# GpSimd weighs heads 0, 1, 4, 5 in place of 0, 2, 4, 6, and every engine's order is cut anew

## The chip, the cores and the metric

The kernel runs on one core of a Trainium2 chip. The metric is the device time of one execution in microseconds; lower is better. The engines are TensorE (PE, matmuls), VectorE (DVE), ScalarE (ACT), GpSimd (POOL) and SyncE (SP, which issues the DMAs). Each works through its own instructions in order and waits on semaphores.

## The reference

Two graph attention layers over 32 graphs of 256 nodes with 256 features, in float32. The first has one head and a 0/1 adjacency:

```python
feat_proj = x @ W_fc + b_fc
logits = q + swapaxes(k, 2, 1)          # q, k: projections of feat_proj to one number
masked = logits + (1 - adj) * -1e9
masked = where(masked >= 0, masked, 0.01 * masked)
x1 = softmax(masked) @ feat_proj + x
```

The second has 8 heads of 32 features; the adjacency enters as a factor under the exponential:

```python
scores = Q K^T / sqrt(32) + a_i + c_j + b_g + log(adj + 1e-9)
out = softmax(scores) @ V + x1
```

## The kernel before

All 32 graphs go through one software pipeline. `over_graphs(step)` runs `step(k)` for k from 0 to 38 on every engine, and a step calls the stages of several graphs: `project0(k - 1, 0)` is the stage project0 of graph k - 1. Most buffers exist twice (`k % 2`). No scheduler is at work: each engine's order is what its `step` function says, written out by hand, and semaphores tie the engines together. A stage's place in its engine's list therefore decides what it waits behind.

The stages of one graph, in the order of the data:

- Layer 0: `load_x`, `x_high` and `x_low` split x into two float32r parts (ScalarE, GpSimd); `project0` (TensorE, bank F, two halves of six matmuls); `fp_high`, `fp_low`; `key_row` transposes the keys; `penalize` and `mask` add the adjacency's penalty and take the maximum; `leak`, `shift_0`, `exp0` (ScalarE); `reciprocal0` (VectorE), `normalize` (GpSimd), `transpose_p0` (TensorE, bank X, four transposes), `p0T_high`, `p0T_low`, `combine0` (two halves of six matmuls), `add_x` gives x1T.
- Layer 1, projections: `x1_high`, `x1_low`; `keys`, `queries`, `node_values` (bank F, twelve matmuls each), split by ScalarE and VectorE into high and low parts; SP's `stack(k, r)` copies them with three DMAs for each quadrant r of 0 to 3 into `stacks` (quadrant r serves heads r and r + 4). `c_row`, `copy_c` and `stack_c` add the rows of c; `split_c` is GpSimd's part of it.
- Layer 1, shifts: `scores(k, h)` (TensorE, two matmuls into the one bank S, after VectorE's `largest(k, h - 1)` has read the head before); when `largest` has all eight, GpSimd's `shift` (four small instructions), `shift_row` (two transposes), `copy_shift` and SP's `stack_shift` put the shifts into the stack.
- Layer 1, shifted scores: `scores_t(k, h)` (two matmuls) writes bank T0 for even h and T1 for odd h. `exp(k, h)` takes the exponential. For a head of `POOL_HEADS` it writes to pT in SBUF and GpSimd's `weigh` multiplies there by wT = adj + 1e-9 (`add_eps`), so the bank is free after the exponential. For the others it writes back into the bank, and VectorE's `weigh` multiplies from there into pT, so the bank is free after the multiply (`t_free`). With POOL_HEADS = (0, 2, 4, 6) all of T0's heads are GpSimd's and all of T1's are VectorE's.
- Layer 1, sums: `denominators(k, g, j)` and `weigh_values(k, g, j)` for head groups g (heads 0 to 3, 4 to 7) and halves j of the nodes are four 32-column matmuls each, in banks D and O. They wait for the multiplies of all heads of their group. `log_d`, `reciprocal_d` (ScalarE), `divide` (VectorE), `add_bv` and `add_x1` (GpSimd, L351 and L388), `store`.

The weights of layer 1 are prepared by `prepare1` on ScalarE (six instructions, L433 to L439) and VectorE (three, L609) at the start of step 2.

pT has one copy only: the exponentials and multiplies of a group wait until D and O of the graph before have been made from it.

Of the kernel before, what the change touches and what calls it, by code (L numbers as in the profile page):

```python
# [20 lines left out]
POOL_HEADS = (0, 2, 4, 6)  # L21
# [8 lines left out]
def build(nc, xT, adj, adjT, W_fc, b_fc, w_q, b_q, w_k, b_k, W_q, b_q1, W_k, b_k1, W_v, b_v, w_g, b_g, outT):  # L30
    ctx = ExitStack()
    with ctx:
# [134 lines left out]
        def _(sp):  # L167
# [90 lines left out]
            def step(k):  # L258
# [27 lines left out]
        def _(pool):  # L286
# [103 lines left out]
            def step(k):  # L390
                if k == 0:
                    prepare()
                if has(k - 2):
                    normalize(k - 2)
                if has(k - 1):
                    penalize(k - 1)
                    add_bfc(k - 1)
                if has(k - 5):
                    add_eps(k - 5)
                if has(k - 6):  # L400
                    add_x1(k - 6)
                if has(k - 4):
                    add_bv(k - 4)
                if has(k - 5):
                    weigh(k - 5, 0)
                    weigh(k - 5, 2)
                if has(k - 3):
                    split_c(k - 3)
                if has(k - 5):
                    weigh(k - 5, 4)  # L410
                if has(k - 2):
                    x1_low(k - 2)
                if has(k - 5):
                    weigh(k - 5, 6)
                if has(k - 4):
                    shift(k - 4)
                if has(k):
                    x_low(k)
            over_graphs(step)

        @block.scalar
        def _(act):
# [121 lines left out]
            def step(k):  # L544
# [4 lines left out]
                if has(k - 2):  # L549
                    shift_0(k - 2)  # L550
                    exp0(k - 2)
                if has(k - 3):
                    q_high(k - 3)
                if has(k - 5):
                    copy_shift(k - 5)
                if has(k - 3):
                    k_high(k - 3)
                if has(k - 6):
                    log_d(k - 6)
                    reciprocal_d(k - 6)  # L560
                if has(k - 2):
                    p0T_high(k - 2)
                if has(k - 5):
                    exp(k - 5, 0)
                    exp(k - 5, 1)
                if has(k - 3):
                    copy_v(k - 3)
                if has(k - 5):
                    exp(k - 5, 2)
                    exp(k - 5, 3)  # L570
                if has(k):
                    x_high(k)
                if has(k - 5):
                    exp(k - 5, 4)
                    exp(k - 5, 5)
                if has(k - 2):
# [5 lines left out]
                if has(k - 5):  # L582
                    exp(k - 5, 6)
                    exp(k - 5, 7)
                if has(k - 1):
                    leak(k - 1)
            over_graphs(step)

        @block.vector
        def _(dve):  # L590
# [111 lines left out]
            def step(k):  # L702
# [4 lines left out]
                if has(k - 2):  # L707
                    add_q(k - 2)
                if has(k - 6):
                    weigh(k - 6, 7)  # L710
                if has(k - 2):
                    reciprocal0(k - 2)
                if has(k - 4):
                    largest(k - 4, 0)
                if has(k - 3):
                    q_low(k - 3)
                    k_low(k - 3)
                if has(k - 6):
                    divide(k - 6)
# [303 lines left out]
```

## Time and profile before

| | |
|---|---|
| median of 3 runs | 591.2 us (588.49 to 592.67) |
| the profiled execution | 589.38 us |
| its span, first to last instruction | 587.6 us |
| TensorE busy | 537.0 us (91%), granted clock 0.991 on average |
| GpSimd, VectorE, ScalarE busy | 460.6, 427.0, 406.4 us |
| DMA | 87.42 MB, mean 149 GB/s |

A profile is one execution. Times count from the span's start. The granted clock is that of TensorE, as a share of 2.4 GHz. A row's "us" is from its first start to its last end, where rows are merged (x24: 24 instructions); matmuls overlap, so the time from start to start is less than a duration. The chain of waits goes back from the last instruction, at each step to what released it; in it a row's time is that by which the chain moved on.

### The profile page before, as it was taken

Reading aid. Unit: us, or ns where it says so; the run is one execution under the profiler, and the core shown is the slowest. Engines: PE = TensorE matmul, PEld = TensorE weight load, DVE = VectorE, ACT = ScalarE, POOL = GpSimd, SP = SyncE. Lnnn points to the kernel's source line nnn. Section 1 sums busy time; section 2 is a strip of 40 time slices with the busy share of each in tenths; the row PEclk is TensorE's granted clock in tenths of the full one; section 3 lists DMA queues with packets and bytes.
Section 4 is the critical chain, followed back from the end, with each engine's and each line's share of the span. In section 5 each row is a group of like instructions: output and inputs, shape, how many; then the busy total and the mean of one; then the engine's idle time right before and its main releaser. Section 6 shows DMA issues by size and latency. Waiting matters only on the chain.

```text
span 587.6 us, 15734 instructions
## 1 busy us (share of the span) xinstructions
PE 537.0 (91%) x5312; PEld 450.7 (77%) x5312; DVE 427.0 (73%) x912; ACT 406.4 (69%) x904; POOL 460.6 (78%) x683
## 2 busy tenths in 40 slices
PE   1288899999999999999999999999999999999774
PEld 1176888888888888878888888888888888886442
DVE  1236778887888888878888878878887887886542
ACT  1445767778767877777777778777777777775333
POOL 8235788888889888888888898888887899866445
PEclk9999999999999999999999999999999999999879
DMA  6126657656656666756666665676666666546601
GB/s 170 51 56 173 152 133 183 163 153 171 165 152 166 173 156 166 182 144 171 169 165 161 168 166 151 173 179 171 154 155 165 161 172 155 133 125 147 148 19 36
DMA packets 70335, 87.42 MB, mean 149 GB/s; under 512 B 10480, under 2 KB 45680, under 8 KB 70256
## 3 DMA queue, kind: packets, MB, share of 16 engines
q1 hardware_dynamic: 70256, 86.42, 57.8%
q8 instruction: 43, 0.70, 0.5%
q14 instruction: 36, 0.29, 0.2%
HBM read 26.62 MB, written 8.39 MB: 60 GB/s over the span
## 4 chain that ended last, share of the span: by engine, by line
PE 78%; SPq 6%; POOL 4%; issue 4%; DVE 3%; DMA 3%; ACT 2%; POOLq 0%; DVEq 0%; ACTq 0%
PE F L763 27%; PE S L860 11%; PE T L892 10%; PE O L916 8%; PE D L903 8%; PE X L763 8%; SPq L231 5%; PE X L797 3%; DMA stacks<-shift_rows 2%; DVE top L685 1%; POOL stacks L295 1%; PE X L787 1%; PE X L847 1%; PE X L872 1%; POOL pT L383 1%
## 5 line engine op out<-in xcount | busy, mean ns | idle before, releaser
L685 DVE TENSOR_REDUCE top<-S 128x2 f32<-128x512 f32 x256 | 177.1, 692 | 60.2 <-PE S L860 54.4
L383 POOL TENSOR_TENSOR pT<-pT,wT 128x512 f32<-128x512 f32 x128 | 164.3, 1293 | 7.5 <-ACT pT L531 4.2
L860 PE MATMUL S<-stacks 98*128 98x256 f32 x512 | 113.1, 302 | 3.1 <-DVE top L685 2.8
L531 ACT ACTIVATE T<-T 128x512 f32<-128x512 f32 x128 | 75.1, 587 | 46.3 <-PE T L892 46.2
L892 PE MATMUL T<-stacks 100*128 100x256 f32 x512 | 96.3, 290 | 8.2 <-DMA stacks<-shift_rows 4.0
L531 ACT ACTIVATE pT<-T 128x512 f32<-128x512 f32 x128 | 76.1, 595 | 38.6 <-PE T L892 38.5
L693 DVE TENSOR_TENSOR pT<-T,wT 128x512 f32<-128x512 f32 x128 | 87.9, 687 | 8.8 <-ACT T L531 5.3
L860 PEld LDWEIGHTS S<-stacks 98*128 98x128 f32 x512 | 78.8, 191 | 19.8 <-issue 15.2
L892 PEld LDWEIGHTS T<-stacks 100*128 100x128 f32 x512 | 74.2, 189 | 12.2 <-DVE pT L693 5.6
L903 PE MATMUL D<-pT,ones 128*32 128x256 f32 x1024 | 71.0, 396 | 0.9 <-DVE pT L693 0.9
L916 PE MATMUL O<-pT,V 128*32 128x256 f32 x1024 | 68.9, 387 | 0.0
L388 POOL TENSOR_TENSOR y_out<-y_out,x1b 128x512 f32<-128x512 f32 x32 | 41.2, 1287 | 22.2 <-DVE y_out L700 20.0
L916 PEld LDWEIGHTS O<-pT,V 128*32 128x32 f32 x1024 | 30.7, 111 | 24.3 <-POOL pT L383 6.0
L340 POOL TENSOR_TENSOR x_lo<-x1T,x_hi 128x512 fp32r<-128x512 f32 x32 | 41.0, 1283 | 10.0 <-ACT x_hi L487 9.1
L903 PEld LDWEIGHTS D<-pT,ones 128*32 128x32 f32 x1024 | 30.8, 112 | 23.6 <-issue 2.3
L763 PE MATMUL F<-w_hi,x_hi 128*128 128x258 f32 x128 | 37.3, 291 | 12.2 <-POOL x_lo L304 12.2
L304 POOL TENSOR_TENSOR x_lo<-x_in,x_hi 128x512 fp32r<-128x512 f32 x32 | 40.9, 1279 | 2.1 <-ACT x_hi L446 2.1
L700 DVE TENSOR_TENSOR y_out<-O,recD 128x512 f32<-128x512 f32 x32 | 22.1, 692 | 27.9 <-PE O L916 27.9
L457 ACT ACTIVATE leaky<-masked,qk 128x256 f32<-128x256 f32 x64 | 29.1, 503 | 17.0 <-DVE top L631 17.0
L335 POOL TENSOR_SCALAR p0n<-p,rec 128x256 f32<-128x256 f32 x64 | 30.1, 481 | 13.3 <-DVE rec L643 13.3
L763 PE MATMUL X<-pT_hi,fp_hi 128*128 128x256 f32 x128 | 36.5, 285 | 1.4 <-DVE pT_lo L647 1.4
L368 POOL TENSOR_TENSOR top1a<-top,ac 128x16 f32<-128x16 f32 x32 | 6.9, 217 | 39.3 <-DVE top L685 39.3
(98 smaller groups left out, 1510.7 us busy)
## 6 DMA issues: line engine op xcount, KB each, us to landing
stacks<-parts SPq DMA_DIRECT2D x384, 128.0 KB, 2.4
x_in<-in_x SPq DMA_DIRECT2D x32, 256.0 KB, 3.2
adj_nat<-in_adj SPq DMA_DIRECT2D x32, 256.0 KB, 2.9
adj_tr<-in_adj_T SPq DMA_DIRECT2D x32, 256.0 KB, 3.0
out<-y_out SPq DMA_DIRECT2D x32, 256.0 KB, 2.8
stacks<-c_rows SPq DMA_DIRECT2D x32, 16.0 KB
stacks<-shift_rows SPq DMA_DIRECT2D x32, 16.0 KB
w<-in_L_gnn_W_fc SPq DMA_DIRECT2D x1, 256.0 KB, 2.8
```

Source lines behind the costliest of these rows:

```text
L304: nc.gpsimd.tensor_tensor(x_lo[k % 2][:, :, :], x_in[k % 2][:, :, :], x_hi[k % 2][:, :, :].bitcast(F32), ALU.subtract).then_inc(xlo_sb, 1)
L340: nc.gpsimd.tensor_tensor(x1_lo[k % 2][:, :, :], x1T[k % 2][:, :, :], x1_hi[k % 2][:, :, :].bitcast(F32), ALU.subtract).then_inc(x1lo_sb, 1)
L383: nc.gpsimd.tensor_tensor(pT[:, h, :, :], pT[:, h, :, :], wT[k % 2][:, :, :], ALU.mult).then_inc(pooled_sb, 1)
L388: nc.gpsimd.tensor_tensor(y_out[k % 2][:, :, :], y_out[k % 2][:, :, :], x1b[k % 2][:, :, :], ALU.add).then_inc(yout_sb, 1)
L531: nc.scalar.activation(dst, halves(T[h % 2][:, :]), ACT.Exp).then_inc(e_sb, 1)
L685: nc.vector.tensor_reduce(top1[k % 2][:, :, column:column + 1], halves(S[:, :]), AX.X, ALU.max).then_inc(top1_sb, 1)
L693: nc.vector.tensor_tensor(pT[:, h, :, :], halves(T[h % 2][:, :]), wT[k % 2][:, :, :], ALU.mult).then_inc(vectored_sb, 1)
L763: op = pe.matmul(dst, l[:, c, t0], r[:, c, t1], start=(n == 0), stop=(n == len(terms) - 1))
L860: op = pe.matmul(halves(S[:, :])[:, t, :], stacks[k % 2][0:SHIFT_ROW, 0, r, g, P * t:P * t + P], stacks[k % 2][0:SHIFT_ROW, 1, r, g, :], s ...
L892: op = pe.matmul(halves(T[h % 2][:, :])[:, j, :], stacks[k % 2][0:ROWS, 1, r, g, P * j:P * j + P], stacks[k % 2][0:ROWS, 0, r, g, :], star ...
L903: op = pe.matmul(halves(D[:, :])[HD * r:HD * r + HD, g, :], ones[:, :], pT[:, 4 * g + r, j, :], start=(j == 0), stop=(j == NT - 1), tile_p ...
L916: op = pe.matmul(halves(O[:, :])[HD * r:HD * r + HD, g, :], V[k % 3][:, j, HD * h:HD * h + HD], pT[:, h, j, :], start=(j == 0), stop=(j == ...
```

## The change

POOL_HEADS becomes (0, 1, 4, 5): in each of the banks T0 and T1 two heads are GpSimd's and two VectorE's. The five `step` functions are written in another order and cut at another place: what was late in step k - 1 and what was early in step k stand in one step now. No stage is added or removed, and no stage's body is changed.

```diff
-POOL_HEADS = (0, 2, 4, 6)
+POOL_HEADS = (0, 1, 4, 5)
```

SP, where the three pieces of quadrant 1 go ahead of the c rows, and quadrant 0 right ahead of them:

```diff
                 if has(k):
                     load_x(k)
-                if has(k - 4):
-                    stack_c(k - 4)
-                    stack(k - 4, 1)
-                    stack(k - 4, 2)
-                if has(k - 5):
-                    stack_shift(k - 5)
-                if has(k - 4):
-                    stack(k - 4, 3)
+                if has(k - 2):
+                    load_adjT(k - 2)
+                if has(k - 3):
+                    stack(k - 3, 0)
+                    stack(k - 3, 1)
+                    stack_c(k - 3)
+                    stack(k - 3, 2)
+                if has(k - 4):
+                    stack_shift(k - 4)
+                if has(k - 3):
+                    stack(k - 3, 3)
                 if has(k):
                     load_adj(k)
-                if has(k - 4):
-                    load_adjT(k - 4)
-                if has(k - 3):
-                    stack(k - 3, 0)
```

VectorE, the new order from the start of a step (the old one is told by the kernel above):

```diff
+                if has(k - 4):
+                    largest(k - 4, 5)
...
+                    add_x(k - 2)
...
+                    largest(k - 4, 6)
...
+                    weigh(k - 5, 6)
...
+                    make_qk(k - 1)
+                    fp_low(k - 1)
...
+                    largest(k - 4, 7)
...
+                    mask(k - 1)
+                    add_q(k - 1)
...
+                    weigh(k - 5, 7)
...
+                    largest(k - 3, 0)
...
+                    k_low(k - 2)
...
+                    reciprocal0(k - 1)
...
+                    largest(k - 3, 1)
...
+                    q_low(k - 2)
...
+                    largest(k - 3, 2)
...
+                    divide(k - 5)
```

GpSimd, one graph's stretch from add_x1 on (y_out), in a steady step; pT are the multiplies of the heads, c_parts is split_c, x_lo<-x1T is x1_low. Before:

```order
L388 TENSOR_TENSOR y_out<-y_out,x1b 128x512
L351 TENSOR_SCALAR x1b<-x1T,bv_col 128x256 x2
L383 TENSOR_TENSOR pT<-pT,wT 128x512 x2
L358 TENSOR_SCALAR c_parts<-ac 128x2
L360 TENSOR_TENSOR c_parts<-ac,c_parts 128x2
L383 TENSOR_TENSOR pT<-pT,wT 128x512
L340 TENSOR_TENSOR x_lo<-x1T,x_hi 128x512
L383 TENSOR_TENSOR pT<-pT,wT 128x512
L368 TENSOR_TENSOR top1a<-top,ac 128x16
```

and now:

```order
L387 TENSOR_TENSOR y_out<-y_out,x1b 128x512
L350 TENSOR_SCALAR x1b<-x1T,bv_col 128x256 x2
L320 TENSOR_SCALAR penalty<-adj_nat 128x512
L357 TENSOR_SCALAR c_parts<-ac 128x2
L359 TENSOR_TENSOR c_parts<-ac,c_parts 128x2
L382 TENSOR_TENSOR pT<-pT,wT 128x512 x3
L339 TENSOR_TENSOR x_lo<-x1T,x_hi 128x512
L367 TENSOR_TENSOR top1a<-top,ac 128x16
L369 TENSOR_TENSOR shift<-ac,top1a 128x16
L374 TENSOR_SCALAR shift_parts<-shift 128x2x8
L376 TENSOR_TENSOR shift_parts<-shift,shift_parts 128x2x8
L382 TENSOR_TENSOR pT<-pT,wT 128x512
```

The penalty stands behind x1b, c_parts ahead of all multiplies, three multiplies (heads 0, 1, 4) ahead of x1_low, and the fourth (head 5) behind the shift.

TensorE, from the c row (L847) to the keys (wk), in a steady step; O and D are weigh_values and denominators, T is scores_t, S is scores. Before:

```order
L847 MATMUL X<-ident,c_parts 2x128 x2
L916 MATMUL O<-pT,V 32x256 x4
L903 MATMUL D<-pT,ones 32x256 x4
L860 MATMUL S<-stacks 128x256 x2
L787 MATMUL X<-ident,qk 128x128 x2
L892 MATMUL T<-stacks 128x256 x2
L763 MATMUL F<-x_hi,wk_hi 128x256
```

and now:

```order
L892 MATMUL T<-stacks 128x256 x2
L847 MATMUL X<-ident,c_parts 2x128 x2
L860 MATMUL S<-stacks 128x256 x2
L916 MATMUL O<-pT,V 32x256 x4
L903 MATMUL D<-pT,ones 32x256 x4
L916 MATMUL O<-pT,V 32x256 x4
L903 MATMUL D<-pT,ones 32x256 x4
L787 MATMUL X<-ident,qk 128x128 x2
L763 MATMUL F<-x_hi,wk_hi 128x256
```

All of group 0 (both halves, where an x4 of the order is eight matmul records of the trace) is made here now, and T's last head stands ahead of the c row. What is left of D and O behind the shift transposes is x8 and x8, in place of x12 and x12; between the shift transposes and it stand the queries now, which stood ahead of them.

ScalarE at the start of the program, from the first graph's leaky scores (leaky) on; wk_hi to wv_hi are prepare1, p is exp0 and pT_hi is p0T_high. Before:

```order
L457 ACTIVATE leaky<-masked,qk 128x256 x2
L433 CAST wk_hi<-wk_raw 128x512
L434 ACTIVATE wq_raw<-wq_raw 128x512
L435 COPY wv<-wg_raw 128x2x2
L436 ACTIVATE bq_col<-bq_raw 128x2
L438 CAST wq_hi<-wq_raw 128x512
L439 CAST wv_hi<-wv 128x516
L463 ACTIVATE shift<-top0q 128x2
L471 ACTIVATE p,sum<-leaky,shift 128x256 x2
L479 CAST pT_hi<-X 128x512
```

and now:

```order
L455 ACTIVATE leaky<-masked,qk 128x256 x2
L461 ACTIVATE shift<-top0q 128x2
L469 ACTIVATE p,sum<-leaky,shift 128x256 x2
L477 CAST pT_hi<-X 128x512
L431 CAST wk_hi<-wk_raw 128x512
L432 ACTIVATE wq_raw<-wq_raw 128x512
L433 COPY wv<-wg_raw 128x2x2
L434 ACTIVATE bq_col<-bq_raw 128x2
L436 CAST wq_hi<-wq_raw 128x512
L437 CAST wv_hi<-wv 128x516
```

The preparation of the weights stands behind the first graph's exponentials and split.

## Rows read from the trace of the kernel before

**Rows 1.** Windows: one stretch (graphs 5 to 31), each engine's busy us, clock, DMA.

```profile
87.25:511.49 424.24, 421.85 (x4318) 360.45 (x4318) 342.31 (x729) 325.31 (x728) 366.62 (x547) 1.00 0.64 163
```

**Rows 2.** Chain of waits, steady part: start us, us, what.

```profile
90.21 0.43 PE D L903 x8
...
106.37 0.43 PE D L903 x8
...
511.49 0.72 PE F L763 x6
...
512.70 0.24 PE S L860 x2
...
513.66 0.22 PE X L847 x2
...
514.45 0.43 PE D L903 x8
514.88 0.43 PE S L860 x2
...
519.33 1.43 PE D L903 x24
...
522.05 0.59 PE X L797 x4
```

**Rows 3.** Chain of waits, filling.

```profile
18.51 0.51 ACT wk_hi L433
...
22.13 0.61 DVE wv_lo L609
...
30.95 1.90 PE F L763 x12
```

**Rows 4.** Chain of waits at 160 us; timeline of SP and of TensorE.

```profile
160.84 1.94 SPq L231
...
162.88 2.25 DMA stacks<-shift_rows
...
324.85 0.65 SPq L252 DMA_DIRECT2D stacks<-shift_rows  x1
...
327.80 0.64 PE L892 MATMUL T<-stacks 100*128 100x256 f32 x4
```

**Rows 5.** Timeline of GpSimd, one steady step: start us, us, what.

```profile
318.07 1.29 POOL L340 TENSOR_TENSOR x_lo<-x1T,x_hi 128x512 fp32r<-128x512 f32 x1
...
325.26 0.62 POOL L321 TENSOR_SCALAR penalty<-adj_nat 128x512 f32<-128x512 f32 x1
...
327.69 1.29 POOL L388 TENSOR_TENSOR y_out<-y_out,x1b 128x512 f32<-128x512 f32 x1
329.15 0.94 POOL L351 TENSOR_SCALAR x1b<-x1T,bv_col 128x256 f32<-128x256 f32 x2 [0.17 <-POOL y_out L388]
330.06 2.55 POOL L383 TENSOR_TENSOR pT<-pT,wT 128x512 f32<-128x512 f32 x2
332.58 0.19 POOL L358 TENSOR_SCALAR c_parts<-ac 128x2 fp32r<-128x2 f32 x1
```

**Rows 6.** The page's groups: line, engine, operation, count, busy, mean ns, idle before.

```profile
L685 DVE TENSOR_REDUCE top<-S 128x2 f32<-128x512 f32 x256 | 177.1, 692 | 60.2 <-PE S L860 54.4
```

**Rows 7.** Draining: a window, then timelines of TensorE, VectorE and GpSimd.

```profile
547.00:550.00 3.00, 0.53 (x3) 0.30 (x2) 1.80 (x3) 0.58 (x1) 1.46 (x5) 1.00 0.35 85
...
550.60 2.79 PE L903 MATMUL D<-pT,ones 128*32 128x256 f32 x24
...
577.73 0.69 DVE L693 TENSOR_TENSOR pT<-T,wT 128x512 f32<-128x512 f32 x1 [1.21 <-ACT T L531]
579.63 0.69 DVE L693 TENSOR_TENSOR pT<-T,wT 128x512 f32<-128x512 f32 x1 [1.21 <-ACT T L531]
...
574.41 5.13 POOL L383 TENSOR_TENSOR pT<-pT,wT 128x512 f32<-128x512 f32 x4
...
582.94 0.69 DVE L700 TENSOR_TENSOR y_out<-O,recD 128x512 f32<-128x512 f32 x1 [2.62 <-PE O L916]
```

More of the change, by code:

```diff
@@ L392, in step @@
                     prepare()
[L393 to L401, printed above, removed]
-                if has(k - 4):
[L403 to L406, printed above, removed]
                 if has(k - 3):
@@ L409, in step @@
                 if has(k - 5):
+                    weigh(k - 5, 0)
+                    weigh(k - 5, 1)
                     weigh(k - 5, 4)
@@ L412, in step @@
                     x1_low(k - 2)
-                if has(k - 5):
-                    weigh(k - 5, 6)
                 if has(k - 4):
                     shift(k - 4)
+                if has(k - 5):
+                    weigh(k - 5, 5)
                 if has(k):
                     x_low(k)
+                if has(k - 1):
+                    add_bfc(k - 1)
+                    normalize(k - 1)
+                if has(k - 3):
+                    add_eps(k - 3)
+                if has(k - 5):
+                    add_x1(k - 5)
+                if has(k - 3):
+                    add_bv(k - 3)
+                if has(k):
+                    penalize(k)
             over_graphs(step)
@@ L548, in step @@
                     prepare1()
[L549 to L570, printed above, removed]
                 if has(k):
@@ L573, in step @@
                 if has(k - 5):
-                    exp(k - 5, 4)
                     exp(k - 5, 5)
+                    exp(k - 5, 6)
                 if has(k - 2):
@@ L582, in step @@
                 if has(k - 5):
-                    exp(k - 5, 6)
                     exp(k - 5, 7)
@@ L586, in step @@
                     leak(k - 1)
+                if has(k - 4):
+                    copy_shift(k - 4)
+                if has(k - 1):
+                    shift_0(k - 1)
+                if has(k - 2):
+                    k_high(k - 2)
+                if has(k - 1):
+                    exp0(k - 1)
+                if has(k - 2):
+                    q_high(k - 2)
+                if has(k - 5):
+                    log_d(k - 5)
+                    reciprocal_d(k - 5)
+                if has(k - 4):
+                    exp(k - 4, 0)
+                if has(k - 1):
+                    p0T_high(k - 1)
+                if has(k - 4):
+                    exp(k - 4, 1)
+                    exp(k - 4, 2)
+                if has(k - 2):
+                    copy_v(k - 2)
+                if has(k - 4):
+                    exp(k - 4, 3)
+                    exp(k - 4, 4)
             over_graphs(step)
@@ L970, in step @@
                 if has(k - 4):
-                    scores(k - 4, 5)
+                    scores(k - 4, 6)
                 if has(k - 1):
                     project0(k - 1, 1)
+                if has(k - 5):
+                    scores_t(k - 5, 7)
                 if has(k - 3):
                     c_row(k - 3)
+                if has(k - 4):
+                    scores(k - 4, 7)
                 if has(k - 5):
```

140 lines of the change are left out of this document (61 added, 79 removed).

## The prediction

> **What bounds the kernel now.** I read the page's first two parts, then the windows, then the chain, then the timelines of SP, GpSimd and TensorE. Between the start of graph 5's projection (87.25 us) and that of graph 31 (511.49 us) TensorE is busy 421.85 of 424.24 us at a clock of 1.00 [rows 1]; the projection stands 2.96 us ahead of the D group in each graph (511.49 and 514.45 [rows 2]). The other engines are idle for 58 (GpSimd) to 99 us (ScalarE) there. So in the steady part only TensorE's own issue time counts, and waits that reach it. The pitch of one graph is to be seen in the chain: the eight-matmul D group starts at 90.21 and 106.37, 16.16 us apart [rows 2]. From 90.21 to 514.45 there are 26 pitches in 424.24 us, 16.32 on average, so 26 x 16.16 = 420.2 leaves 4.0 us of stalls. The reader is to see where they come from in the chain at 160.84: an SP issue of 1.94 us in place of 0.6, then the transfer of the shift rows (2.25 us), which holds T's first matmuls [rows 4]. Outside the steady part lie 87.25 us of filling and 76.1 us of draining (511.49 to 587.6), over a quarter of the span, and there TensorE does wait.
>
> **The change part by part.** The sum is made against the profiled execution, 589.4 us with a span of 587.6; the median of the runs is 591.2, so I add 1.8 at the end.
>
> Work: every instruction stays, four heads of eight still go to GpSimd (1.26 us from start to start: two from 330.06 to 332.58 [rows 5]). Only the order and the heads differ.
>
> TensorE's issue time in the steady part: entering the 32-column D/O matmuls costs about 0.14 us (24 of them take 1.43, eight take 0.43 [rows 2], so one is 0.054 and 24 are 1.29), and leaving them costs 0.19 into S (0.43 in place of 0.24) and 0.16 into transposes (0.59 for four, 0.43 without it). Before, there are two such blocks a graph, one left into S and one into transposes; after, there are two again, of 32 matmuls each, one left into the key row's transposes and one into S. So 0.63 us of switches before and 0.63 after: term 0, between -0.1 and +0.2 a graph (-3 to +5 in all).
>
> Steady stalls: SP used to issue the c rows and six pieces of the stack between the end of T's head 7 and the shift rows. Now head 7 stands right behind projection 1, stack quadrant 1 goes out ahead of the c rows, and only three pieces stand between c and shift. Before, the shift rows' issue stands at 324.85 and T's first matmuls at 327.80; with 2.24 us of flight that is 0.7 us of slack [rows 4]. After, SP is free when ScalarE has copied the shift rows, some 0.8 us behind the transposes; T's head 0 comes 4.4 us behind them, so the slack is 1.4 us or so, and a slow issue (1.3 us extra) is absorbed. Of the 4.0 us I take 2 back: the same slow issues can strike quadrant 3 (about 1 us of slack). Bounds 0 and -4.
>
> Filling, two parts. First, prepare1 (the second layer's weights) stood at the start of step 2, ahead of the first graph's exponentials: ScalarE's block starts at 18.51, VectorE's ends at 22.74 [rows 3], 4.2 us in which graph 0 stood still and TensorE with it. Since the steps are cut elsewhere now, the block stands behind the split of graph 0's transposed probabilities. There it runs beside combine0 of graph 0 (12 cold matmuls, 2.9 us). I lay it out: exponentials from 18.6, transposes from 21.0, combine0 from 23.5, projection of graph 1 at 26.5 in place of 30.95 [rows 3]. VectorE ends prepare1 at about 27.1, 0.6 late for add_x, which projection 1 covers. Gain 4.4. Against it the query split now waits behind exp0, some 0.5 us in two rounds, and one more S matmul pair a round comes early. I take -4.5 for filling (bounds -2 and -6), with a share of the stall in round 5.
>
> Draining, three parts. (a) Between S's last head and the shift transposes TensorE has nothing to do: 0.53 busy us in 547 to 550 [rows 7]; behind it stand 48 D/O matmuls, whose first 24 take 2.79 us, at half rate. Now 16 of the 48 stand ahead of that wait. 16 x 0.106 (2.79 less some 0.25 for the tail of the last, over 24) is 1.7 us at half rate, 0.9 at full; two graphs, -2.6. Against it GpSimd's multiply of head 5 now comes behind the shift and holds the other 32: 1.26 us twice, less the S pair between, +1.3. (b) Bank T1 carried all four VectorE heads: T matmul, exponential, multiply, 1.90 us from one to the next [rows 7], 7.6 a graph, while T0 turned over in about 1.2 (the multiply of 0.69 less). Now each bank has two short and two long: 2 x (1.2 + 1.9) = 6.2. With all of VectorE's and ScalarE's work in between, 1.4 each for graphs 29 and 30, and as much again because scores run one head further ahead and the two chains stop catching each other: -5. (c) In the last graph VectorE ends 1.4 us sooner, but GpSimd has 5.13 us of multiplies from 574.41 [rows 7], so -0.8; and 32 rather than 40 matmuls follow the last multiply, -0.4. Sum -7.5, bounds -3 (a half of (a) and (c) alone) and -10.
>
> The clock: the slow block at 550.60 shows half rate (1.2 GHz) behind the idle at 547 to 550. The Trainium skill, TensorE: Matmul & The Clock Gate, section "What's actually happening", says that the default is the throttled clock and that activity releases it. By that rule, with less idle time ahead of the blocks, (a) would be worth up to 1.3 us more a graph (32 matmuls at 0.106 and the 0.054 of full rate are 1.7 apart, less the part that runs at full rate already).
>
> Sum: 0 - 2 - 4.5 - 7.5 = -14 us: 575.4 against the profiled run, 577.2 against the median.
>
> **The place where it can turn: GpSimd's queue.** Penalize moves from ahead of add_x1 to behind it, and a third multiply (head 4) with it stands ahead of x1_low, on which keys wait. From the start of the second D/O block: block 1.86, S 0.43, VectorE's maximum first (0.69 [rows 6]), divide 0.69 [rows 7] and 0.08 over to GpSimd, add_x1 to x1b 1.46, x1b 0.91, penalize 0.7, c parts 0.4, three multiplies 3.78 (two in 2.52), x1_low 1.29, 0.15 to TensorE: 12.4 us [rows 5]. TensorE's own way from there to keys: six groups of six at 0.72, 13 pairs at 0.24, two blocks at 1.86, transposes 0.43 + 0.22 + 0.38, S 0.43: 12.6 [rows 2]. So 0.2 us is left, the thinnest cover of all. Each 0.1 us beyond costs 2.6 us over 26 graphs. On GpSimd I go by starts: three multiplies by their printed durations (1.29) would be 3.88 and leave 0.1. The Trainium skill, Perfetto Trace Analysis, section "GPSIMD Instruction", says to time this engine by start-to-start spacing, not by the reported duration; by it 12.4 stands, by the durations 12.5, and neither is over.
>
> Other added waits: VectorE waits for exp0's sums ahead of S's head 1 (sums at about 9.15 of the pitch, maximum done by 10.0, next S at 10.5); T's head 4 waits for VectorE's multiply of head 2 (14.5 against 15.0). Both are covered by 0.3 to 0.5.
>
> **The rivals.**
> 1. The queue above decides. For it: the thin cover, and that add_eps, bias and normalize run in the same queue. Against it: the engine has 366.62/26 = 14.1 us of work in 16.2 [rows 1]. It costs 26 x (lateness - 0.2). The gains of 14 are used up at 0.75 us late, and from about 1.0 late it is over 1% slower: with 1.2 late 26 us, 603.
> 2. Same: the fill and drain gains don't come, since the chain finds another way as long (SP's flight of the stack pieces, GpSimd's wait for divide), and the steady part is TensorE's as before: -3 from prepare1, -2 from the last graph: 586.
> 3. The queue is late by a little, 0.4 us: 26 x 0.2 = 5 us, 582. It is faster still.
> 4. The change does nothing in the steady part, since heads 1 and 5 for 2 and 6 touch no wait of TensorE's there. That I hold true; it is part of the forecast.
>
> **How the numbers follow.** Forecast 577.2: chance 0.58, own range 571 to 583. Rival 3: 0.12. Rival 2: 0.2, of which 0.04 is over 1% faster. Rival 1: 0.1, of which 0.06 ends slower by over 1% and 0.04 within it. A measurement of this kernel tells about 1% from no change, 5.9 us. Faster by over 1% (below 585.3): 0.58 + 0.12 + 0.04 = 0.74. Within: 0.16 + 0.04 = 0.2. Slower: 0.06. The low end takes every gain at its bound but the last few us (-20): 569; the high end takes rival 2 and the gentle half of 1: 588.
>
> **What would show it.** Projection of graph 1 at 26 to 27 us; D groups 16.16 us apart with fewer than 2 us of stalls in 26 pitches; no wait of T for the shift rows over 0.3; from the last projection to the end 67 to 71 us, with the D/O group ahead of the shift transposes. Wrong would be: a pitch of 16.3 or more, with keys (F from wk) waiting for x_lo from GpSimd; or TensorE waiting for VectorE's maximum at S's head 2.

## The result, and the profile after

The changed kernel takes 587.0 us (median of 16 runs, 584.8 to 588.2); the kernel before took 591.0 in its runs on the same chips. The ratio is 0.992, with an interval of 0.990 to 0.994: faster, by 4 us and not by 14. The profiled execution took 587.0 us with a span of 585.2, against 587.6 before. One thing about this pair of profiles matters below: TensorE's mean granted clock differs from one execution to another of the same kernel. It was 0.977 to 0.988 in the 16 executions of the changed kernel, and 0.977 in the profiled one; in 43 further executions of the kernel before it was 0.964 to 0.989, and the profiled one lies above them all (0.991).

The windows of the profiled execution, cut where [rows 1] were cut (82.40 is the start of graph 5's projection, 511.95 that of graph 31); the columns are the length, then the busy time and the instructions of PE, PEld, DVE, ACT and POOL, the granted clock, the DMA share and GB/s:

```profile
82.40:511.95 429.55, 427.52 (x4318) 364.55 (x4318) 368.55 (x729) 319.18 (x729) 364.82 (x548) 1.00 0.64 162
```

The three stretches against before: filling 82.4 for 87.25 (-4.8), the 26 steady graphs 429.5 for 424.24 (+5.3), draining 73.2 for 76.1 (-2.9). The sum is -2.4, which is the difference of the spans. So the filling did what was forecast (-4.5), the steady part lost where it was to win 2, and the draining gave less than half of its 7.5.

TensorE's busy time hides the loss: it is busy 427.52 of 429.55, though it does the same work that took 421.85 [rows 1]. Matmuls last 0.28 us and start 0.12 us apart, so a short wait between two of them looks like work here. The busy time of VectorE does show something, since it rose. Its instructions by line and shape, between 150 and 450 us (busy us and mean ns, then its idle time ahead of them):

```profile
L639 DVE TENSOR_TENSOR top0q<-top,qk 128x2 f32<-128x2 f32 x18 | 18.2, 1011 | 0.6
L685 DVE TENSOR_REDUCE top<-S 128x2 f32<-128x512 f32 x146 | 100.0, 685 | 17.4 <-PE S L860 15.0
```

`add_q`, an addition of two numbers per partition, takes 1.01 us on average, more than the maximum over 512 numbers (0.685). What happens beside it is to be seen in the timelines of VectorE and of GpSimd around 320 us (start, duration, line, operation):

```profile
319.96 1.21 DVE L639 TENSOR_TENSOR top0q<-top,qk 128x2 f32<-128x2 f32 x1
321.09 0.68 DVE L693 TENSOR_TENSOR pT<-T,wT 128x512 f32<-128x512 f32 x1
321.69 0.68 DVE L685 TENSOR_REDUCE top<-S 128x2 f32<-128x512 f32 x1
```

```profile
319.87 1.29 POOL L382 TENSOR_TENSOR pT<-pT,wT 128x512 f32<-128x512 f32 x1
...
326.69 1.29 POOL L387 TENSOR_TENSOR y_out<-y_out,x1b 128x512 f32<-128x512 f32 x1 [1.65 <-DVE y_out L700]
...
330.31 3.79 POOL L382 TENSOR_TENSOR pT<-pT,wT 128x512 f32<-128x512 f32 x3
334.06 1.27 POOL L339 TENSOR_TENSOR x_lo<-x1T,x_hi 128x512 fp32r<-128x512 f32 x1
...
336.36 1.29 POOL L382 TENSOR_TENSOR pT<-pT,wT 128x512 f32<-128x512 f32 x1
```

The addition starts 0.09 us behind GpSimd's multiply of head 5 and ends (321.17) when that multiply ends (321.16). Between 60 and 520 us the addition is held like this in 25 of 28 graphs (1.00 to 1.23 us, ending within 0.03 us of the multiply); in the other three it takes 0.16. Behind it come VectorE's multiply of head 7 and the maximum of S's head 0, done at 322.37, and only then S's head 1 can go. TensorE, in the same stretch (heads 0, 1 and 2 of S):

```profile
320.56 0.48 PE L860 MATMUL S<-stacks 98*128 98x256 f32 x2
...
322.18 0.28 PE L763 MATMUL F<-x_hi,wq_lo 128*128 128x256 f32 x1
322.51 0.47 PE L860 MATMUL S<-stacks 98*128 98x256 f32 x2
...
324.78 0.50 PE L860 MATMUL S<-stacks 98*128 98x256 f32 x2
```

The last matmul of the queries starts at 322.18, and head 1 of S 0.33 us behind it in place of the usual 0.12: that is the wait. Over the 24 graphs between 100 and 500 us these waits add up to 4.2 us.

GpSimd's multiply of head 5 stands at 319.87 in one graph and at 336.36 in the next: 16.49 us. That is the pitch of the whole kernel now (429.5 / 26 = 16.52 on average).

The draining, in TensorE's timeline from the D and O matmuls of graph 30 on (before: [rows 7]):

```profile
565.65 1.07 PE L903 MATMUL D<-pT,ones 128*32 128x256 f32 x16
566.54 1.05 PE L916 MATMUL O<-pT,V 128*32 128x256 f32 x16
568.44 0.74 PE L892 MATMUL T<-stacks 100*128 100x256 f32 x4 [0.86 <-DMA stacks<-shift_rows]
569.63 0.99 PE L892 MATMUL T<-stacks 100*128 100x256 f32 x4 [0.45 <-ACT pT L529]
571.53 2.87 PE L892 MATMUL T<-stacks 100*128 100x256 f32 x8 [0.91 <-DVE pT L693]
574.33 1.08 PE L916 MATMUL O<-pT,V 128*32 128x256 f32 x8
...
578.99 1.04 PE L916 MATMUL O<-pT,V 128*32 128x256 f32 x16
```

and its windows (the clock is the eighth number, behind the five engines):

```profile
568.00:571.00 3.00, 1.73 (x8) 1.13 (x8) 0.91 (x2) 1.97 (x5) 2.10 (x2) 1.00 0.19 65
571.00:572.00 1.00, 0.47 (x2) 0.40 (x2) 1.00 (x2) 0.24 (x1) 1.00 (x2) 0.84 0.78 262
572.00:576.00 4.00, 4.00 (x24) 2.30 (x26) 1.45 (x3) 2.36 (x4) 3.14 (x3) 0.50 0.00 0
576.00:578.00 2.00, 2.00 (x24) 0.98 (x20) 0.00 (x0) 0.00 (x0) 0.00 (x0) 0.50 0.00 0
```

From 568 to 572 TensorE is busy 2.2 of 4 us, at full clock until 571 (from 571 to 572 it is 0.84 on average); then the granted clock is 0.50 (1.2 GHz, half of 2.4) for the last transposed scores and for most of the 64 D and O matmuls of graph 31, which all stand behind them: they run from 574.33 to 580.03, 4.3 us of it behind VectorE's last multiply (done at 575.75). In the profiled execution of the kernel before, the same stretch of the last graph ran at full clock, and a part of its D and O matmuls stood ahead of the last transposed scores; its windows and TensorE's timeline:

```profile
573.00:577.00 4.00, 1.67 (x10) 1.26 (x10) 1.49 (x3) 2.58 (x5) 3.81 (x4) 1.00 0.19 66
577.00:583.00 6.00, 4.75 (x69) 2.42 (x67) 1.45 (x3) 2.90 (x5) 2.45 (x2) 1.00 0.00 0
```

```profile
577.24 0.64 PE L916 MATMUL O<-pT,V 128*32 128x256 f32 x8
577.70 0.61 PE L903 MATMUL D<-pT,ones 128*32 128x256 f32 x8
578.47 0.50 PE L892 MATMUL T<-stacks 100*128 100x256 f32 x2 [0.16 <-DVE pT L693]
...
581.32 1.51 PE L916 MATMUL O<-pT,V 128*32 128x256 f32 x24
```

### The profile page after: what moved, and what is told of

The parts are those of the page before. It is cut to its first block and busy times, and to the rows that moved or that the text cites. A ratio compares the mean times of both kernels' runs of the same rounds, so it can differ in the third digit from the quotient of the medians.

```text
span 585.2 us, 15733 instructions
## 1 busy us (share of the span) xinstructions
PE 546.1 (93%) x5312; PEld 457.4 (78%) x5312; DVE 455.5 (78%) x912; ACT 398.8 (68%) x904; POOL 457.9 (78%) x683
## 5 line engine op out<-in xcount | busy, mean ns | idle before, releaser
L382 POOL TENSOR_TENSOR pT<-pT,wT 128x512 f32<-128x512 f32 x128 | 162.4, 1293 | 0.3 <-ACT pT L529 0.3
L860 PE MATMUL S<-stacks 98*128 98x256 f32 x512 | 115.0, 307 | 7.2 <-DVE top L685 4.4
L892 PE MATMUL T<-stacks 100*128 100x256 f32 x512 | 98.3, 294 | 2.8 <-DVE pT L693 1.1
L693 DVE TENSOR_TENSOR pT<-T,wT 128x512 f32<-128x512 f32 x128 | 88.0, 688 | 12.4 <-ACT T L529 9.5
L892 PEld LDWEIGHTS T<-stacks 100*128 100x128 f32 x512 | 75.7, 193 | 6.1 <-DVE pT L693 2.8
L916 PE MATMUL O<-pT,V 128*32 128x256 f32 x1024 | 76.3, 394 | 0.0
L903 PE MATMUL D<-pT,ones 128*32 128x256 f32 x1024 | 75.6, 392 | 0.0
L763 PE MATMUL F<-w_hi,x_hi 128*128 128x258 f32 x128 | 37.4, 292 | 12.4 <-POOL x_lo L303 12.4
L763 PE MATMUL F<-x_hi,wk_hi 128*128 128x256 f32 x128 | 39.1, 305 | 0.6 <-DVE fp_lo L622 0.3
L631 DVE CUSTOM_DVE_ANT_0 masked<-X,penalty 128x256 f32<-128x256 f32 x64 | 24.6, 422 | 17.8 <-PE X L787 17.8
```

The lines of the kernel that those rows point to most:

```text
L382: nc.gpsimd.tensor_tensor(pT[:, h, :, :], pT[:, h, :, :], wT[k % 2][:, :, :], ALU.mult).then_inc(pooled_sb, 1)
L693: nc.vector.tensor_tensor(pT[:, h, :, :], halves(T[h % 2][:, :]), wT[k % 2][:, :, :], ALU.mult).then_inc(vectored_sb, 1)
L763: op = pe.matmul(dst, l[:, c, t0], r[:, c, t1], start=(n == 0), stop=(n == len(terms) - 1))
L860: op = pe.matmul(halves(S[:, :])[:, t, :], stacks[k % 2][0:SHIFT_ROW, 0, r, g, P * t:P * t + P], stacks[k % 2][0:SHIFT_ROW, 1, r, g, :], s ...
L892: op = pe.matmul(halves(T[h % 2][:, :])[:, j, :], stacks[k % 2][0:ROWS, 1, r, g, P * j:P * j + P], stacks[k % 2][0:ROWS, 0, r, g, :], star ...
L903: op = pe.matmul(halves(D[:, :])[HD * r:HD * r + HD, g, :], ones[:, :], pT[:, 4 * g + r, j, :], start=(j == 0), stop=(j == NT - 1), tile_p ...
```

## The experiments

Two theories of the steady part stood against each other: A, that GpSimd's multiply holds VectorE's small addition, and that what waits for the addition sets the pitch; B, that GpSimd's own queue is too long (the prediction's rival 1 or 3). Each expectation is as it was written ahead of the run.

**The hold taken away.** In the changed kernel, `add_q` as two additions of one column, with the query's number as a per-partition operand:

```diff
-nc.vector.tensor_tensor(top0q[k % 2][:, :], top0[k % 2][:, :], qk[k % 2][:, :, 0], ALU.add).then_inc(top0q_sb, 1)
+for t in range(NT):
+    op = nc.vector.tensor_scalar(top0q[k % 2][:, t:t + 1], top0[k % 2][:, t:t + 1], qk[k % 2][:, t, 0:1], 1.0, ALU.add, ALU.mult)
+op.then_inc(top0q_sb, 1)
```

> The changed kernel with one edit: add_q adds the queries with two tensor_scalar instructions (one tensor from SBUF and a per-partition scalar) in place of one tensor_tensor with two tensors from SBUF. Theory A (port): VectorE's add_q, 965 ns on average in the changed kernel against 155 before, is held until GpSimd's multiply of head 5 ends; that makes the next maximum late, S's head 1 starts about 0.2 us late, and it closes a ring of 16.50 us through GpSimd's queue. Then add_q falls to two of under 0.2 us, S's head 1 no longer waits, the pitch falls to 16.25 to 16.35 (keys and GpSimd's x1_low are then the next ring) and the time by 4 to 7 us, to 0.980 to 0.985 of before (the changed kernel is 0.992). Rival B (queue alone, my first rival of the prediction): the pitch of 16.50 is only GpSimd's longer queue ahead of keys, add_q's length is a by-product; then add_q gets short and the pitch stays at 16.5, the time at 0.992. If a scalar operand takes the shared path too, add_q stays at about 1 us and nothing is told apart.

Measured: 581.0 us, ratio 0.985 (0.982 to 0.988), span 577.0. One more instruction a graph on VectorE, and 6 us less than the changed kernel at the medians, 4 by the ratios. Its steady windows, and VectorE and GpSimd at the place of the addition:

```profile
81.65:505.38 423.73, 422.39 (x4318) 363.08 (x4317) 353.30 (x755) 315.78 (x729) 363.34 (x547) 1.00 0.65 164
```

```profile
316.77 0.33 DVE L640 TENSOR_SCALAR top0q<-top,qk 128x1 f32<-128x1 f32 x2
317.02 0.68 DVE L695 TENSOR_TENSOR pT<-T,wT 128x512 f32<-128x512 f32 x1
```

```profile
316.65 1.29 POOL L382 TENSOR_TENSOR pT<-pT,wT 128x512 f32<-128x512 f32 x1
```

GpSimd's multiply stands at the same place, 0.12 us ahead of the addition, and no longer holds it. The steady part is 423.73 for 429.5: 5.8 us came back, which is all that the change had lost there and 0.5 more. VectorE's busy time in it falls from 368.55 to 353.30. TensorE's wait ahead of S's head 1 is gone (0.11 to 0.12 us behind the last matmul of the queries in all 25 graphs between 100 and 500 us). Four later kernels with the same `add_q` have steady parts of 423.7 to 425.0, so it isn't one lucky execution. Theory A holds.

**GpSimd's queue shortened.** In the changed kernel, `penalize` stands ahead of `add_x1`, in a stretch in which GpSimd waits 1.65 us for the division:

```diff
+if has(k):
+    penalize(k)
 if has(k - 5):
     add_x1(k - 5)
...
-if has(k):
-    penalize(k)
```

> The changed kernel with one edit: GpSimd's penalize stands ahead of add_x1, in the 1.65 us in which GpSimd waits for divide, and no longer behind add_bv. It takes 0.7 us out of the ring, whichever link closes it. Theory A and rival B both expect a pitch of 16.25 or less with TensorE the bound, 6 us less than the changed kernel, 0.982 of before. Under A add_q still takes about 0.9 us here. If the pitch stays at 16.5, the ring doesn't go through this queue at all and both fall.

Measured: 607.3 us, ratio 1.030 (1.026 to 1.033), a miss for both theories. The waits between 100 and 500 us (total, times, longest) and one of the places:

```profile
POOL penalty L320 <- DMA adj_nat<-in_adj: 58.9, 23, 3.7
```

```profile
319.34 0.62 POOL L320 TENSOR_SCALAR penalty<-adj_nat 128x512 f32<-128x512 f32 x1 [2.04 <-DMA adj_nat<-in_adj]
```

The adjacency that `penalize` reads is loaded by SP behind the last piece of the stack, so it comes 2 us later than the new place wants it, and `add_x1` and all behind it stand in GpSimd's queue meanwhile. What it does say for the theories: `penalize` could not have stood earlier without its load, and a delay of this queue does reach TensorE (its weight loads for the keys waited 9.7 us for `x1_low`, once in each of 24 graphs). The run does not tell A from B, and both had expected a gain; the run above and the probe below tell them apart.

**The two halves of the change.** The heads alone, with the order of before (GpSimd has 0, 1, 4, 5 in the slots of 0, 2, 4, 6; VectorE 2, 3, 6, 7, with head 6 behind `fp_low`):

> The kernel before, in its own order, with heads 0, 1, 4, 5 on GpSimd (in the places of 0, 2, 4, 6; VectorE's 2, 3, 6 in those of 1, 3, 5, the last behind fp_low, and 7 where it was). The steady part is TensorE's at 16.16 as before. Theory: the banks matter only where T's heads follow each other closely, at the end: -1 to -3 us from draining, 0.995 to 1.000 of before. Rival: the heads carry the gain of the whole change (-4 us or more), or T's head 7 waits less and the steady part gains as well.

Measured: 616.0 us, ratio 1.045 (1.042 to 1.048), a miss. Waits between 100 and 500 us, and VectorE at one of them:

```profile
DVE pT L693 <- ACT T L531: 38.3, 24, 1.6
```

```profile
310.11 0.69 DVE L693 TENSOR_TENSOR pT<-T,wT 128x512 f32<-128x512 f32 x1 [1.59 <-ACT T L531]
310.72 0.68 DVE L685 TENSOR_REDUCE top<-S 128x2 f32<-128x512 f32 x1
```

In the old order VectorE's first multiply stands where head 1 was ready; head 2 is ready 1.6 us later, and the maximum that S waits for stands behind it. TensorE then waits for VectorE twice a graph, 0.4 us for T's next head in that bank (10.0 us in 24 graphs at its weight loads) and 0.3 for that maximum (6.9 in 23). The pitch rises to (535.04 - 88.40) / 26 = 17.2 us.

The order alone, with the heads of before (GpSimd 0, 2, 4, 6; VectorE 1, 3, 5, 7 in the new slots):

> The changed kernel's order with GpSimd's heads 0, 2, 4, 6 as before. Theory: T's head 7 now stands 1.4 us behind head 5's pair and needs bank T1, which is VectorE's head 5 with a multiply; TensorE waits 0.6 to 0.8 us a graph there, pitch 17.1 to 17.4, time +15 to +25 us over the changed kernel, 1.02 to 1.035 of before. So the heads would be what makes the new order possible and not a gain by themselves. Rival: the ring of 16.50 through GpSimd stays the bound and hides this wait; time as the changed kernel's, 0.992.

Measured: 609.2 us, ratio 1.031 (1.028 to 1.034), as expected; the pitch is 17.16 us. Waits between 100 and 500 us:

```profile
PEld T L892 <- DVE pT L693: 20.8, 24, 0.9
```

A head of T waits for VectorE's multiply of a head two before it, in the same bank, once a graph (0.87 us on average, where 0.6 to 0.8 was expected). So each half alone costs 18 to 26 us, and the whole gains 4: the heads and the order need each other. The prediction's rival 4 said that the choice of heads touches no wait of TensorE's in the steady part; alone it does.

**The filling alone.** The kernel before, with `prepare1` behind the first graph's own items on ScalarE and VectorE, and nothing else. On ScalarE (on VectorE it moves in the same way, to just ahead of `add_x`):

```diff
-if k == 2:
-    prepare1()
...
 if has(k - 2):
     p0T_high(k - 2)
+if k == 2:
+    prepare1()
```

> The kernel before with one step moved on two engines: at step 2 prepare1 comes behind the first graph's own small items, as in the changed kernel; heads, order and the draining steps stay. Theory A (the filling term of the prediction is right, and it is the part of the gain that the changed kernel kept): the second projection of the trace starts some 4 to 5 us earlier, steady pitch and drain stay, in all about 0.993 (587). Rival B (the step is hidden anyway, the changed kernel's early start comes from its order): within 0.2% of before. Rival C (weights of layer 1 come too late for graph 0, the first keys wait): slower by 1 to 3 us.

Measured: 586.7 us, ratio 0.993 (0.990 to 0.996), span 584.3: theory A.

```profile
83.40:507.37 423.97, 421.93 (x4318) 360.83 (x4317) 342.33 (x729) 324.96 (x729) 365.43 (x547) 1.00 0.64 164
```

Graph 5 starts at 83.40 for 87.25 (-3.9), the steady part is that of before (423.97 for 424.24), and so is the draining (76.9 for 76.1). One call, moved on two engines, gives as much as the whole change.

**A control.** The kernel before with the two-column addition split as above, where GpSimd waits at that time and the addition took 0.15 us:

> Control: the kernel before with add_q written as two one-column additions with a per-partition operand instead of one addition of two tensors; nothing else. In before that addition takes 0.15 us, since it stands in a stretch in which GpSimd waits. Theory A (the gain of the same edit in the changed kernel came from GpSimd's multiply no longer holding VectorE): here there is nothing to win, ratio 0.998 to 1.003, the two additions about 0.2 us each. Rival B (the two-instruction form is better by itself, or the run before it was luck of the chip): this kernel gets faster by about 1% too.

Measured: 591.0 us, ratio 1.001 (0.998 to 1.004). The form alone gives nothing; what it gave in the changed kernel came from where the addition stands.

The profile of this run shows something else as well. But for the split addition its draining steps are those of the kernel before, and yet its last graph ran at half clock:

```profile
574.00:578.00 4.00, 1.88 (x10) 1.37 (x10) 1.39 (x2) 2.46 (x6) 4.00 (x4) 1.00 0.20 66
...
580.00:585.00 5.00, 4.52 (x41) 2.00 (x44) 0.69 (x1) 1.81 (x3) 0.34 (x1) 0.50 0.00 0
```

Its draining took 80.2 us (510.40 to 590.6), against 76.1 and 76.9 in the two profiles of this order whose last graph had the full clock. So the clock of the last graph is not a property of the order alone.

**The hold by itself.** In the kernel before, two tiny additions with no reader at three places of each steady graph, first one of one column with a per-partition operand, then one of two tiles:

```diff
+def probe_tensors():
+    nc.vector.tensor_tensor(probes[:, 0:2], ac_bias[:, :], ac_bias[:, :], ALU.add)
+def probe_scalar():
+    nc.vector.tensor_scalar(probes[:, 2:3], ac_bias[:, 0:1], ac_bias[:, 1:2], 1.0, ALU.add, ALU.mult)
```

> The disputed cost by itself, in the kernel before: VectorE gets two tiny additions at three places of each steady graph, first one of a column with a per-partition operand (128x1), then one of two tiles (128x2), all in SBUF. Place 1, behind ac: GpSimd is in a 1.29 us multiply. Place 2, behind the multiply of head 5: GpSimd is in x1_low (1.28). Place 3, behind the lower parts of the keys: GpSimd is in its 0.48 us operations with one tile (xb). Theory A (GpSimd's operation on two tiles holds VectorE's addition of two tiles until it ends, and not the per-partition form): at places 1 and 2 the addition of two tiles takes 0.3 to 1.2 us, and ends with GpSimd's operation, the per-partition form 0.15 to 0.25; at place 3 both 0.15 to 0.25. Rival B (it is held by the program's own waits, such as the semaphores of add_q): all six near 0.2. Rival C (any GpSimd operation holds any VectorE one on SBUF): both forms long at all places. The time may rise by 5 to 30 us.

Measured: 621.9 us in one run, 31 us over the kernel before and so just outside the expected 5 to 30. VectorE's timeline at the three places of one graph, and GpSimd's beside it:

```profile
306.59 0.20 DVE L663 TENSOR_SCALAR probes<-ac_bias 128x1 f32<-128x1 f32 x1
306.71 0.15 DVE L660 TENSOR_TENSOR probes<-ac_bias 128x2 f32<-128x2 f32 x1
...
312.02 0.20 DVE L663 TENSOR_SCALAR probes<-ac_bias 128x1 f32<-128x1 f32 x1
312.14 1.16 DVE L660 TENSOR_TENSOR probes<-ac_bias 128x2 f32<-128x2 f32 x1
...
316.42 0.70 DVE L660 TENSOR_TENSOR probes<-ac_bias 128x2 f32<-128x2 f32 x1
```

```profile
306.65 0.94 POOL L315 TENSOR_SCALAR xb<-x_in,bfc_col 128x256 f32<-128x256 f32 x2
...
310.74 2.54 POOL L384 TENSOR_TENSOR pT<-pT,wT 128x512 f32<-128x512 f32 x2
...
315.82 1.29 POOL L341 TENSOR_TENSOR x_lo<-x1T,x_hi 128x512 fp32r<-128x512 f32 x1 [0.88 <-ACT x_hi L488]
```

The addition of two tiles ends at 313.30 and 317.12, GpSimd's two-tile operations at 313.28 and 317.11. The per-partition form beside the same multiply takes 0.20 (0.201 to 0.207 in all 94), and beside GpSimd's operation on one tile both forms are short (0.15 for the addition of two tiles in all 31 graphs). No semaphore stands at these places. Theory A.

**The draining: the clock.** To the kernel with the scalar `add_q`, 25 matmuls that compute nothing are added in the last three steps, in TensorE's gaps, into a bank that has no reader left:

```diff
+def fill(n):
+    pe.wait_ge(v_sb, count(BATCH))
+    pe.wait_ge(ac_sb, count(BATCH))
+    for _ in range(n):
+        pe.matmul(F[:, 0:NODES], w0_hi[:, 0, 0:P], w0_hi[:, 0, 0:NODES], start=True, stop=True)
...
+if k == BATCH + 3:
+    fill(3)
 if has(k - 4):
     scores_t(k - 4, 2)
```

> The changed kernel with the scalar add_q, and in the last three steps 25 extra matmuls of 128 x 256 (0.12 us each at full clock, into a bank that nobody uses any more) in the gaps in which TensorE waits. Theory A (in the drain the granted clock falls to half behind stretches in which TensorE is only some 50% busy, and this ate the drain's gain): with the gaps filled the clock stays at 1.0 more of the time in the last 30 us, the blocks of 32 D and O matmuls take about 1.8 us each instead of 3.4, the span falls by 2 to 4 us against the same kernel without them (577.0 in its profile; ratio 0.978 to 0.982). Rival B (the clock is held down by load, not by gaps): more half clock, 1 to 3 us longer. Rival C (the drain hangs on data, not on the clock): within 0.7 us.

Measured: 577.8 us, ratio 0.979 (0.975 to 0.982), span 576.2. Theory A: it is 3 us less at the medians than the same kernel without filler (581.0), and the intervals of the two just touch. The mean granted clock was 0.984 to 0.999 in its six executions, against 0.971 to 0.988 in the six without filler. The span fell by 0.8 us only, where 2 to 4 were expected.

```profile
552.00:560.00 8.00, 7.75 (x62) 4.35 (x64) 3.53 (x6) 2.20 (x5) 5.42 (x8) 0.58 0.01 2
560.00:571.00 11.00, 10.07 (x118) 6.40 (x110) 3.27 (x5) 6.48 (x12) 6.28 (x5) 1.00 0.15 49
```

The last 11 us of TensorE's work run at full clock, and the 64 D and O matmuls behind the last transposed scores take 3.7 us (567.37 to 571.03), in place of 5.3 without filler and 5.7 in the changed kernel. One stretch of half clock stays (552 to 560). The draining, from graph 31's projection, is 70.2 us for 71.6 without the filler.

**The draining: the order.** The same kernel without filler, with the last graph's 32 D and O matmuls of group 0 ahead of the transposed scores of head 6:

> The changed kernel with the scalar add_q; for the last graph alone the 32 D and O matmuls of group 0 stand ahead of the transposed scores of head 6 instead of behind head 7, where before's order had most of them. Theory A (the drain lost since the new order leaves all 64 D and O matmuls of the last graph behind its last transposed scores: 5.2 us of TensorE at the end against 3.0 before): the first 32 run in the wait for VectorE's multiplies, the end comes 1 to 2.5 us earlier, ratio 0.981 to 0.984. Rival B (at half clock they delay heads 6 and 7 by as much as they save): within 0.7 us of 577.

Measured: 582.1 us, ratio 0.986 (0.982 to 0.990). Theory A fails: nothing is gained over the same kernel in its own order (0.985). B had the direction, though its number missed too: the span is 580.4, not within 0.7 of 577. TensorE:

```profile
566.58 1.06 PE L918 MATMUL O<-pT,V 128*32 128x256 f32 x8 [0.32 <-POOL pT L382]
...
570.13 0.74 PE L894 MATMUL T<-stacks 100*128 100x256 f32 x4
572.72 1.23 PE L905 MATMUL D<-pT,ones 128*32 128x256 f32 x16 [1.85 <-DVE pT L695]
```

The block runs at half clock and holds heads 6 and 7 until 570.13; then TensorE waits 1.85 us for VectorE's multiplies. The two together (filler and interleaving) ask whether it pays at full clock:

> The filler kernel (577.8, profile 576.2) with the last graph's D and O matmuls of group 0 ahead of its transposed scores of head 6, and 8 more filler matmuls ahead of group 1. Theory A (the interleaving paid nothing before since it ran at half clock; at full clock the 32 matmuls take 1.7 us and hide in the wait for VectorE): 0.5 to 1.5 us less than the filler kernel, ratio 0.976 to 0.978. Rival B (heads 6 and 7 are on the path, each us in front of them is lost): 0.5 to 1.5 us more, 0.980 to 0.982.

Measured: 578.9 us, ratio 0.980 (0.978 to 0.983): no gain either. The clock was full, and still VectorE's last multiply ended 9.2 us behind the first transposed scores of the graph (560.22 to 569.40), for 6.7 with the filler alone: heads 6 and 7 are on the path, rival B. And the filler with a larger dose:

> The filler kernel with 45 filler matmuls in place of 25, the added ones in the gaps some 28 to 15 us ahead of the end, in front of the half-clock stretch (551.9 to 560) that the 25 left. Theory A (that stretch is brought by gaps too): it goes, the O and D matmuls of graph 30 run at full clock, another 1 to 2.5 us less, ratio 0.975 to 0.977. Rival B (the gaps ahead of it are too small to matter, and the added matmuls stand in front of scores that were on time): 0 to 2 us more than the filler kernel, half clock stays.

Measured: 577.2 us, ratio 0.978 (0.975 to 0.980), span 575.4. The half clock from 552 to 560 is gone (1.00 in each window of 3 us from 546 to 573), but the time is the same as with 25 within the interval, where 0.975 to 0.977 was expected. Nor is it shown that the added matmuls brought the clock back. The kernel of the run before this one has the same instructions as the kernel with 25 up to the first transposed scores of its last graph, with no filler added in that part, and ran this stretch at full clock:

```profile
552.00:560.00 8.00, 6.59 (x79) 3.56 (x79) 3.55 (x6) 3.12 (x7) 5.55 (x8) 1.00 0.11 35
```

And the kernel with 45 had a stretch of lower clock elsewhere (0.66 from 540 to 545, with TensorE busy 4.93 of 5 us) that the one with 25 had not. The fastest kernels of the study are the ones with 25 and 45, 2.1 and 2.2% under the kernel before.

## Why the prediction was wrong in size

**Filling, -4.5: right.** The changed kernel gained 4.8 there and `prepare1` alone 3.9, and the projection of graph 1 stood at 26.2 us, laid out for 26.5.

**Steady, -2: wrong, and this is the step that failed.** The prediction checked VectorE's way to the S matmuls at one place, behind exp0's sums ("maximum done by 10.0, next S at 10.5"), and called it covered. It has no term for `add_q`, which stands two instructions ahead of the maximum of S's head 0 and took 0.15 us in before, where it ran in GpSimd's idle time. The new order puts it 0.1 us behind the start of a 1.29 us multiply on GpSimd, where it takes 1.0 to 1.2 us in 25 of 28 graphs. The term that was never written down is 26 x 0.22 = 5.8 us, measured by taking the hold away. TensorE's waits ahead of S's head 1 make up most of it (4.2 us in 24 graphs). The Trainium skill, SBUF — State Buffer, section "Who interferes with whom", states it: a VectorE instruction with two SBUF inputs contends with a GpSimd one that reads SBUF, through a read interface that the two share, and whichever issues second is blocked. The trace agrees for two-tile operations of GpSimd (1.16 and 0.70 us, ending together); beside an operation of GpSimd with one tile no hold is seen here (0.15 us at 306.71), and there the measurement decides.

The rest of the steady term was too hopeful as well. Without the hold the steady part is 423.7 us, 0.5 under before in place of 2. The switches did come out near 0, as costed: the median pitch is 16.19 without the hold and 16.17 in before.

**The thin cover of GpSimd's queue, rivals 1 and 3: the pitch came, its cause did not.** The sign named for failure was a pitch of 16.3 or more with the keys waiting for x_lo from GpSimd. The pitch was 16.5, but the keys waited for x_lo in 3 of 24 graphs, 0.7 us in all:

```profile
PEld F L763 <- POOL x_lo L339: 0.7, 3, 0.4
```

The queue took the time that was forecast: from the start of the second D and O block (322.92) to the end of x1_low (335.33) it is 12.4 us. So the thin cover held, and the loss came at a place that no rival named. Rival 2's number, 586, is nearest to the 587.0 measured, but by luck: it rests on the filling giving 3, the draining 2 and the steady part nothing.

**Draining, -7.5: the mechanism mostly right, and the pair of profiles misleading.** Up to the first transposed scores of the last graph, (a) and (b) were to give 6.3 us; behind that point (c) was to give 1.2. The profiled pair says 4.3 and a loss of 1.4. The nine profiles with one of the two orders in the draining, from graph 31's projection on, with TensorE's mean granted clock (the second one up to the last D or O matmul):

| kernel | to the first transposed scores | clock | from there to the end | clock |
|---|---|---|---|---|
| before | 60.8 | 0.92 | 15.3 | 1.00 |
| before, `prepare1` moved | 61.6 | 0.89 | 15.3 | 1.00 |
| before, scalar `add_q` | 62.7 | 0.86 | 17.6 | 0.73 |
| changed | 56.5 | 0.91 | 16.8 | 0.71 |
| changed, scalar `add_q` | 55.8 | 0.91 | 15.8 | 0.84 |
| the same, 25 filler matmuls | 56.0 | 0.94 | 14.2 | 1.00 |
| the same, 45 filler matmuls | 55.1 | 0.97 | 14.3 | 1.00 |
| scalar `add_q`, interleaved | 55.2 | 0.91 | 18.3 | 0.79 |
| the same, 33 filler matmuls | 53.7 | 1.00 | 16.5 | 1.00 |

(The last two have another order in their last graph, so only their first column compares.)

So (c) came out nearly as written at either clock: 14.2 for 15.3 with the full clock, 16.8 for 17.6 with about 0.72. What the profiled pair compares is the new order at a low clock with the old one at the full clock, and that was luck: of the four profiles with the old order in the draining, the probe's included, only two had the full clock there (17.6 in the third row, same order). The prediction costed the D and O matmuls of its last graph at the full clock; where the clock fell, VectorE's last multiply still started 0.75 us earlier, but from its end to the kernel's end it was 9.45 us in place of 7.28, and 7.41 with the filler. For (a) and (b), 4.3 to 5.0 came at like clocks (0.91 against 0.92) of the forecast 6.3; at the full clock the same instructions as in the row of 56.0 took 53.7, so the clock alone moves this stretch by 2.3. (The two halves of (b) as written add up to 5.6 and not to 5.) How the shortfall divides over (a) and (b) stays open.

The gaps alone don't predict the clock either. In the kernel before, 4 us with 1.67 busy (573 to 577) were followed by full clock; in the changed kernel 4 us with 2.2 busy were followed by half, and so were 4 us with 1.88 busy in the old order with the scalar `add_q`. In the last graph of all the kernels here the clock fell to half in eight of the ten profiles without filler, whatever the order; it stayed up in two, both of the old order, and in all three with filler. Why it stayed up in the two is not shown.

The sum by what was measured: -4.8 + 5.3 - 2.9 = -2.4 in the spans, -4 at the medians. Without the hold it is -10.6 in the spans.

## What to carry to other kernels

When an instruction is moved on one engine, look at what the neighbour engine is doing at its new time, not only at what it waits for: here a tiny VectorE operation with two SBUF tensors took as long as GpSimd's two-tensor operation beside it still had to run, and writing it with a per-partition operand took the cost away. A list of instructions by mean duration shows this at once (1.01 us for two elements), where the busy time of the bounding engine shows nothing and the list of its waits names no engine. A schedule and a split of work that were tuned together can't be tried apart. And where TensorE has gaps, one profile of each kernel is not enough to read a gain of a few microseconds: the clock it was granted there differed between executions of the same instructions, so compare the clock first, or look at several profiles.

## What the runs showed of the hardware

- A VectorE addition of two SBUF tiles of 128x2 lasted from 0.15 to 1.23 us, by when it started in GpSimd's two-tile operation; it ended with it to 0.03 us. The 128x1 addition with a per-partition operand stayed at 0.20 to 0.21 at the same places. GpSimd's multiply did not get longer (1.29).
- The same addition beside GpSimd's operation on a single tile (0.47 us each) took 0.15, in all 31 graphs of the probe.
- TensorE's granted clock fell to 0.50 at full load in the draining (572 to 578), behind 4 us in which it was busy 2.2, the first 3 of them with the clock at 1.00. With matmuls that compute nothing in the gaps it stayed at 1.00 for the last graph in three profiles of three; without them it fell to half in eight of ten.
- The same instructions got different clocks in different executions: 552 to 560 us at 0.58 in one profile and at 1.00 in another, and the last graph in the order of before at 1.00 in two profiles and at 0.73 on average in a third, which made it 2.2 us longer.
